# The place of the normalise in VectorE's order, between attention and mlp

## What was changed

DVE's loop over the steps calls the normalise after the log series and ahead of the plus, instead of after the copy of the projection. No instruction is added or taken away.

```diff
             for s in range(STEPS):
                 if is_tile(s - 1):
                     w.dve_log(dve, s - 1, 1)
+                normalise(s - 4)
+                if is_tile(s - 1):
                     w.dve_plus(dve, s - 1, (s - 1) % 2, 0)
                 if is_tile(s):
                     if s == 0:
                         dve.wait_ge(w.consts_in, 48)
                     dve.wait_ge(projected, s + 1)
                     w.dve_copy_ab(dve, s, s % 2, ab_ps[:])
-                normalise(s - 4)
                 statistics(s - 3)
                 state(s - 1, 0)
                 if is_tile(s):
```

## The computation

```python
def rat_write(res, y, wod_w, wab_w, wab_b, du_w, du_b):
    b, l, _ = res.shape
    o_d = y @ wod_w.T
    A_B = y @ wab_w.T + wab_b
    out = o_d[..., :H]
    delta_low = o_d[..., H:]
    ...
    delta = jax.nn.softplus(delta_low @ du_w.T + du_b)
    ...
    A_neg = -jax.nn.softplus(A_logit)
    A_bar = jnp.exp(delta * A_neg)
    B_bar = (A_bar - 1.0) / (A_neg - SSM_EPS) * B_proj
    B_bar_skip = delta * B_skip
    ...
    return (hs * A_full + out * B_full).reshape(b, l, H * C)

def rat_read(res, W, gamma, beta, num_outputs):
    b, l, _ = res.shape
    x = res.reshape(b, l, H, C)
    y = jnp.einsum('blhc,hoc->bloh', x, W)
    mu = y.mean(-1, keepdims=True)
    var = y.var(-1, keepdims=True)
    yn = (y - mu) * jax.lax.rsqrt(var + EPS)
    yn = yn * gamma.reshape(num_outputs, H) + beta.reshape(num_outputs, H)
    return yn.reshape(b, l, num_outputs * H)
```

## Where the time went without the edit

| | before |
|---|---|
| median of 3 runs | 2832.0 us (2831.89 to 2840.41) |
| the profiled execution | 2835.28 us, span 2833.5 us |
| DVE busy, 1400 to 1500 us | 96.50 us |
| PE busy, same stretch | 86.70 us, granted clock 0.77 |
| ACT busy, same stretch | 75.70 us |
| POOL busy, same stretch | 47.69 us |

### Its profile

How to read it: one execution, slowest core, us unless ns; L and a number is a source line. 1 busy time by engine, 2 the same in 40 slices (tenths; PEclk the granted TensorE clock), 3 DMA queues, 4 the chain that set the end, 5 groups by cost and what they waited for, 6 DMA issues and landing times. The chain is left out here.

```text
span 2833.5 us, 37949 instructions
## 1 busy us (share of the span) xinstructions
PE 2451.4 (87%) x14016; PEld 1592.4 (56%) x14016; DVE 1481.9 (52%) x2837; ACT 1153.6 (41%) x1820; POOL 1093.1 (39%) x737
## 2 busy tenths in 40 slices
PE   5899977888879999958887799999999982699997
PEld 4666645555534444426665667777777761355553
DVE  2555543343335555529999203444444456477775
ACT  1222214343414444436777303232324232677772
POOL 7647400000016878855444001222212134566651
PEclk9999988999979999987777799999999996799998
DMA  5243323212130121025544501222222129444444
GB/s 208 100 168 113 125 90 126 94 63 93 63 100 28 51 62 55 18 98 196 199 151 138 212 15 45 71 79 74 90 75 89 60 83 260 96 112 112 112 101 115
DMA packets 102536, 293.13 MB, mean 103 GB/s; under 512 B 13761, under 2 KB 55233, under 8 KB 78446
## 3 DMA queue, kind: packets, MB, share of 16 engines
q1 hardware_dynamic: 89134, 237.59, 23.3%
q0 software_dynamic: 13248, 53.48, 8.9%
HBM read 219.38 MB, written 92.64 MB: 110 GB/s over the span
## 5 line engine op out<-in xcount | busy, mean ns | idle before, releaser
L1727 POOL TENSOR_TENSOR e_drive<-e_od,e_coef 128x1536 f32<-128x1536 f32 x16 | 68.4, 4274 | 637.2 <-DVE e_coef L1708 637.2
L2384 DVE TENSOR_TENSOR ef_xs<-e_up_ps,e_silu 128x256 f32<-128x256 f32 x128 | 53.1, 423 | 441.3 <-issue 165.3
L2273 PE MATMUL e_out_ps<-ef_wd_xb,ef_xs 128*128 128x512 f32 x512 | 264.5, 598 | 2.5 <-DVE ef_xs L2384 2.5
L2259 PE MATMUL e_gate_ps<-ef_inv,de_wg 128*128 128x256 f32 x1024 | 246.3, 384 | 17.6 <-DMA ef_inv<-y_t 12.1
L2267 PE MATMUL e_up_ps<-ef_inv,de_wu 128*128 128x256 f32 x1024 | 242.8, 380 | 0.0
L1495 ACT ACTIVATE c_p<-c_s_ps 128x1024 f32<-128x1024 f32 (+1 forms) x160 | 150.1, 938 | 226.0 <-PE c_s_ps L1446 224.0
L2259 PEld LDWEIGHTS e_gate_ps<-ef_inv,de_wg 128*128 128x128 f32 x1024 | 187.1, 192 | 50.2 <-issue 23.1
L2267 PEld LDWEIGHTS e_up_ps<-ef_inv,de_wu 128*128 128x128 f32 x1024 | 195.5, 191 | 26.7
L1382 POOL TENSOR_TENSOR c_total<-c_total,c_p 128x1024 f32<-128x1024 f32 x96 | 200.0, 2083 | 12.8 <-ACT c_p L1495 3.8
L2336 ACT ACTIVATE e_silu<-e_gate_ps 128x256 f32<-128x256 f32 x128 | 46.2, 382 | 340.1 <-PE e_gate_ps L2259 339.8
L376 PE MATMUL a_fw<-a_xt,a_dft 128*128 128x256 f32 x768 | 173.1, 387 | 12.8 <-ACT a_sq L447 12.1
(11 more groups left out here) (264 smaller groups left out, 5200.3 us busy)
## 6 DMA issues: line engine op xcount, KB each, us to landing
a_xf<-in_x_twice SPq DMA_DIRECT2D x16, 1024.0 KB, 6.0
a_xl<-in_x_twice SPq DMA_DIRECT2D x16, 1024.0 KB, 7.8
h<-a_xn SPq DMA_DIRECT2D x16, 1024.0 KB, 10.4
b_x<-h SPq DMA_DIRECT2D x16, 1024.0 KB, 6.9
d_hs<-h SPq DMA_DIRECT2D x16, 1024.0 KB, 7.4
hs<-d_hs SPq DMA_DIRECT2D x16, 1024.0 KB, 4.9
e_hs<-hs SPq DMA_DIRECT2D x16, 1024.0 KB, 4.8
e_res<-h SPq DMA_DIRECT2D x16, 1024.0 KB, 4.8
```

The costliest lines, as they stand in the source:

```text
L1727: self.nc.gpsimd.tensor_tensor(out, od, coef, ALU.mult).then_inc(self.drive_ready, 1)
L2259: last = nc.tensor.matmul(gate_ps[n % 2][:, 0:N], wg[:, c, m * P:(m + 1) * P], y[:, g % 2, c, :], start=(c == 0), stop=(c == HC - 1))
L2273: nc.tensor.matmul(out_ps[t % GT][:], lhs, wo[:, m, 0:H], start=(m == 0), stop=(m == MC - 1))
```

## Expected

The prediction took DVE to bound the kernel between attention and mlp at 19.0 us a step. With 17.3 us a step after the change, 13 steps x 1.7 = 22 us are saved, giving 2809 us, range 2796 to 2822.

## Measured

New time over old: 0.9974, so close to no change.

| | before | after |
|---|---|---|
| median of 12 runs | 2835.4 us (2831.1 to 2840.5) | 2827.3 us (2822.9 to 2832.0) |
| ratio, 95% interval | | 0.9974 (0.9965 to 0.9982) |
| the profiled execution's span | 2833.5 us | 2826.1 us |
| mean step, 4th to 16th log series | 19.00 us | 18.60 us |
| POOL busy, 1400 to 1500 us, 23 instructions | 47.69 us | 63.01 us |

The change makes the kernel 0.26% faster, 5 to 10 us, where 22 us were forecast. From the first log series to the mlp's first product on DVE it is 332.0 us before and 326.2 after, so 5.8 of the 7.4 us between the two spans lie in this stage.

What follows compares the result with a forecast made beforehand.

Steps and rivals of the forecast that it cites:

- the 0.3%: Whole kernel: time stays within 0.3% of before, chance 0.09; faster had 0.87, slower 0.04.
- The normalise waits for POOL, and elsewhere it doesn't: Normalise on DVE: its two halves take 4.23 us beside POOL, 1.0 us in the new place, saving 3.2 us a step.
- The coefficients come 1.2 us later and DVE loses little by it: Coefficients and drive come 1.2 us later; DVE has that much other work until the drive ends.
- DVE's own step then takes 16.0 us: DVE's loop between attention and mlp: its own step falls from 19.0 to about 16.0 us, 39 us over 13 steps.
- The loop through ACT and PE holds 17.3 us a step: ACT and PE follow less far: their loop needs 16.5 to 17.8 us a step, taken as 17.3.
- The way to the other side: Std, coefficients, decay and roots close a loop through ACT, with waits of PE: 19.5 us a step, 2839 us.
- The margin of std: Std on ACT came 1.2 us before the log series ended; the normalise's new place waits for it, and that margin goes.

## Afterwards

### Why the prediction was wrong

The prediction said 2809 us (2796 to 2822), 22 us less than before; measured were 2827.3 us against 2835.4, 8 us less. The direction was right, the size was not: the change lies within the 0.3% to which the prediction had given a chance of 0.09.

The names first. A step is one turn of DVE's loop in this stage, 19.00 us before the change; it begins with the log series. The normalise (d_yn) is the group of operations that was moved. POOL makes the drive in it (d_drive), and then the skip (d_skip): two products and an addition to the state. DVE ends the step with three passes over the state (d_hs), of which the first needs the drive.

**The normalise waits for POOL, and elsewhere it doesn't: right.** Its pair of operations went from 4.23 to 1.00 us, and so in every step that has a drive and a normalise.

**The coefficients come 1.2 us later and DVE loses little by it: right in size, in part by luck.** They came 1.1 us later. The last operation of the statistics (d_var), just ahead of the passes, takes 0.17 us alone. Before, it took 1.25 us and ended with the skip's addition (1445.72 against 1445.70); after, it took 1.18 and ended with the drive (1422.58 against 1422.55). So about 1.0 us of waiting for the later drive took the place of a wait for the skip that the prediction had carried along without seeing it.

**DVE's own step then takes 16.0 us: this is the step that failed.** It took the rest of DVE's step over with its old durations. The three passes over the state went from 5.25 to 7.86 us, and that is the main cause of the small gain: 2.61 of the 3.23 us. They now run beside POOL's skip, and the two engines take turns at whole instructions; DVE's step is 18.47 us. With the skip left out of the changed kernel the passes went back to 5.27 us and the mean step to 17.11 us, the kernel to 2803.9 us. One of its steps, 17.40 us long, is 15.9 us without DVE's two waits for ACT in it (0.91 and 0.55 us): with the old durations of the passes the prediction's sum holds. With POOL writing memsets in that place it was 17.11 us again and 2807.4 us, so neither a busy POOL nor its writing to the skip's tile holds these passes. That it is the reading in the skip's operations is argued from this, and not shown by itself.

The wait at the old place had been doing work: while DVE stood in the normalise behind POOL's drive and first product, and went on to the statistics, POOL got the skip done, and the passes found it idle. Taking the normalise away did not take away the need to share; DVE met the same POOL operations one group later. The Trainium skill's page "SBUF — State Buffer", section "Who interferes with whom", states such a rule: a VectorE instruction with two inputs in SBUF contends with GpSimd instructions that read SBUF, not with those that only write, and the loser is blocked for the whole instruction. The traces agree with that rule: a pass took 1.75 us beside memsets, up to 2.90 beside the skip.

The trace of before held the right sum. In the steps at the start of the stage, which have no normalise, the passes begin as soon as the drive is done, and they are as long as after the change; the timeline of DVE before shows one:

```profile
1301.08 0.17 DVE L1663 TENSOR_SCALAR d_poly<-d_soft 128x48 f32<-128x48 f32 x1
...
1310.04 2.74 DVE L1763 TENSOR_TENSOR d_hs<-d_hs,d_drive 128x1536 f32<-128x1536 f32 x1
1312.70 0.68 DVE L1653 TENSOR_TENSOR d_spin<-d_delta_ps,d_du_bias 128x512 f32<-128x512 f32 x1
1313.31 2.22 DVE L1767 TENSOR_TENSOR d_hs<-d_hs,d_decay 128x1536 f32<-128x1536 f32 x1
1315.63 2.88 DVE L1770 TENSOR_TENSOR d_hs<-d_hs,d_drive 128x1536 f32<-128x1536 f32 x1
1318.44 0.17 DVE L1663 TENSOR_SCALAR d_poly<-d_soft 128x48 f32<-128x48 f32 x1
```

That step takes 17.36 us. With a normalise that waits for nobody (1.12 us after the change, from its reciprocal's start to the next operation's) it is 18.5 us; measured were about 18.47 in most steps, 18.60 on average. Over the 13 steps that have both a drive and a normalise that is 5 to 7 us, and the stage became 5.8 us shorter.

**The loop through ACT and PE holds 17.3 us a step: right in size, but it wasn't reached.** Without the skip the changed kernel ran at 17.11 us, and in most of its steps DVE stood idle behind ACT, for up to 0.91 us ahead of the normalise and mostly about 0.55 us ahead of the log series. With the skip DVE needs 18.5 us itself, and the loop seldom shows. The way to the other side, a loop through std and the coefficients at 19.5 us a step, did not come: the mean step was 18.60 us.

**The margin of std, the standard deviation that ACT hands to the normalise, is lost: wrong in most steps, and small.** It still came 0.4 to 2.8 us ahead of the end of the log series in 10 of the 13 steps, and later in three. Two of these waited visibly, 0.90 and 0.37 us; with a wait of 0.27 us for PE in another step, they make most of the difference between 18.47 and 18.60 us. The margin was lost in most steps only at the shorter step of the run without the skip.

### What to carry to other kernels

Where an instruction is long because it waits for another engine's instruction, ask what that engine will be doing when the next of its kind comes: the wait may only move. Look for a step in the same trace that already has the new order (a ramp, a step without the part that moves); its length is worth more than a sum of durations from the old order. An instruction whose record is long though it shows no idle time is best compared with the same instruction where the neighbouring engine is idle.

### What the runs showed of the hardware that I had not expected

- VectorE and GpSimd alternated instruction by instruction where the passes and the skip met, and both became longer: after the change a pass that runs 1.75 us beside an idle GpSimd took 2.2 to 2.9, a skip product that ran 1.34 us before took 2.67, and the skip's addition 2.93 where it took 1.52.
- The drive's recorded 4.29 us seems to hold such a wait itself. With the skip left out of the kernel before, one drive began 0.3 us later against DVE's decay product than the next and was 0.3 us shorter; they ended 2.86 and 2.85 us after that product. The timeline of DVE:

```profile
1409.65 1.75 DVE L1714 TENSOR_TENSOR d_decay<-d_plus 128x1536 f32<-128x1536 f32 x1
...
1426.67 1.75 DVE L1714 TENSOR_TENSOR d_decay<-d_plus 128x1536 f32<-128x1536 f32 x1
```

and POOL's timeline in the same run:

```profile
1410.27 3.99 POOL L1728 TENSOR_TENSOR d_drive<-d_od,d_coef 128x1536 f32<-128x1536 f32 x1 [13.00 <-ACT d_od L1626]
...
1426.98 4.29 POOL L1728 TENSOR_TENSOR d_drive<-d_od,d_coef 128x1536 f32<-128x1536 f32 x1 [12.69 <-DVE d_coef L1709]
```

No drive of this stage ran without that product beside it, so this stays inferred.

- A TENSOR_SCALAR of two elements a partition (d_var) took 1.18 us where GpSimd's drive was running, 1.25 beside the skip's addition, 1.64 where the drive and then memsets ran, and 0.17 where GpSimd was idle. BATCH_NORM_STATS beside the drive took no longer than without it (1.27 and 1.28 us for two).
